# Row inverses on VectorE, thirteen early tiles, b_out by a product with ones, and a last layer in halves

**Trace summary.** The page is one execution under the profiler, slowest core; times in us unless marked ns, Lnnn a source line. Parts: engine busy times, 40 slices in busy tenths (PEclk is TensorE's granted clock), DMA queues, the critical chain, the costliest instruction groups (busy, mean ns, idle before and its releaser), DMA issues.

```text
span 2197.2 us, 27492 instructions; the slowest of 8 cores (2185.9 to 2197.2 us)
## 1 busy us (share of the span) xinstructions
PE 1734.9 (79%) x7336; PEld 615.6 (28%) x7336; DVE 1640.8 (75%) x1718; ACT 2010.6 (92%) x1758; POOL 1965.7 (89%) x612
## 2 busy tenths in 40 slices
PE   5878888788877877788877877788878878777778
PEld 2322222222222222222222222222222222222234
DVE  6657787777777787777777787777777687777685
ACT  4589999999999999999999999999999999999821
POOL 4369999999999999999999999999999999999950
PEclk9979999999999999999999999999999899999999
DMA  8400101010010101010000001010100006100121
GB/s 242 122 13 1 25 1 25 0 25 1 6 20 1 25 1 25 1 25 1 16 10 11 15 1 25 1 25 1 25 1 12 4 1 186 50 1 1 49 87 77
DMA packets 16450, 63.57 MB, mean 29 GB/s; under 512 B 3120, under 2 KB 3504, under 8 KB 15152
## 3 DMA queue, kind: packets, MB, share of 16 engines
q1 hardware_dynamic: 13088, 49.75, 7.6%
q0 software_dynamic: 3216, 12.06, 3.2%
HBM read 50.93 MB, written 8.39 MB: 27 GB/s over the span
## 4 chain that ended last, share of the span: by engine, by line
ACT 42%; PE 28%; issue 14%; DVE 13%; POOL 1%; DMA 1%; ACTq 1%; DVEq 0%; SPq 0%; POOLq 0%
ACT yr L736 24%; ACT yr L747 15%; DVE yr L592 12%; PE pS L355 10%; PE pp L294 5%; PE pA L448 5%; PE pp L304 3%; PE pp L517 2%; ACT sE L762 1%; PE pS L492 1%; DMA xst<-x 1%; POOL wr L833 1%; PE pA L304 1%; PE pS L315 1%; ACTq L731 0%
## 5 line engine op out<-in xcount | busy, mean ns | idle before, releaser
L833 POOL TENSOR_TENSOR wr<-yr 128x2048 bf16<-128x2048 f32 x512 | 1838.5, 3599 | 86.3 <-ACT yr L747 76.8
L592 DVE SCALAR_TENSOR_TENSOR yr<-yr,pS 128x1024 f32<-128x1024 f32 x1024 | 1206.3, 1218 | 476.1 <-ACT yr L736 474.8
L736 ACT ACTIVATE yr<-pS 128x1024 f32<-128x1024 f32 x1024 | 1016.2, 1065 | 36.2 <-PE pS L355 33.7
L747 ACT ACTIVATE yr<-yr 128x2048 f32<-128x2048 f32 x512 | 1003.1, 1959 | 0.0
L355 PE MATMUL pS<-Qh,Kh 68*128 68x512 bf16 x2048 | 623.5, 386 | 401.8 <-DVE yr L592 393.0
L448 PE MATMUL pA<-wr,Vs 128*128 128x512 bf16 x2048 | 708.7, 387 | 2.8 <-POOL wr L833 2.8
L355 PEld LDWEIGHTS pS<-Qh,Kh 68*128 68x128 bf16 x2048 | 141.3, 97 | 810.7 <-issue 801.8
L448 PEld LDWEIGHTS pA<-wr,Vs 128*128 128x128 bf16 x2048 | 191.0, 97 | 323.9 <-issue 127.2
L294 PE MATMUL pp<-XnT,Wkq 128*128 128x512 bf16 x768 | 229.4, 388 | 3.2 <-ACT XnT L720 3.2
L294 PE MATMUL pp<-XnT,Wvg 128*128 128x512 bf16 x768 | 222.9, 379 | 0.9 <-ACT Vs L705 0.9
L294 PEld LDWEIGHTS pp<-XnT,Wkq 128*128 128x128 bf16 x768 | 75.4, 99 | 97.4 <-issue 14.1
(11 more groups left out here) (63 smaller groups left out, 793.1 us busy)
## 6 DMA issues: line engine op xcount, KB each, us to landing
xst<-x SPq DMA_DIRECT2D x32, 512.0 KB, 5.8
xt<-x SPq DMA_DIRECT2D x16, 512.0 KB, 7.5
y<-xt SPq DMA_DIRECT2D x16, 512.0 KB, 2.6
Kh<-st SPq DMA_DIRECT2D x14, 512.0 KB
Wkq<-w_kq POOLq DMA_DIRECT2D x8, 512.0 KB, 5.2
Wvg<-w_vg POOLq DMA_DIRECT2D x8, 512.0 KB, 5.1
wffn<-w_ffn SPq DMA_DIRECT2D x1, 4096.0 KB, 34.1
Qh<-st SPq DMA_DIRECT2D x14, 256.0 KB
```

What stands on the lines that cost most here:

```text
L592: vector.scalar_tensor_tensor(out=yr[:, o:o + 1024], in0=yr[:, o:o + 1024], scalar=0.5 / EPS, in1=pS[u % 2][:], op0=ALU.add, op1=ALU.mult) ...
L736: scalar.activation(out=yr[:, o:o + 1024], in_=pS[u % 2][:], func=AF.Abs_reciprocal_sqrt).then_inc(s_p1, 1)
L747: scalar.activation(out=yr[:, o:o + 2048], in_=yr[:, o:o + 2048], func=AF.Abs_reciprocal_sqrt, bias=EPS * EPS, scale=2.0 * EPS).then_inc(s ...
L833: gpsimd.tensor_tensor(out=wr[b % YB][:], in0=yr[:, o:o + 2048], in1=yr[:, o:o + 2048], op=ALU.mult).then_inc(s_sq, 1)
```

**Timings so far.**

| | before |
|---|---|
| median of 3 runs | 2198.3 us (2197.94 to 2200.68) |
| profiled execution's own time | 2198.7 us |
| its span on the slowest core | 2197.2 us (all cores 2185.9 to 2197.2) |
| granted TensorE clock, mean of that core | 0.971 of full speed |
| busy: ScalarE, GpSimd, TensorE, VectorE | 92%, 89%, 79%, 75% |
| VectorE in the middle: two seconds, an evacuation | 2.35 us, 0.74 us |
| VectorE in the tail per tile: add, two half statistics, their sum, normalise, two half adds | 1.21, 2 x 0.69, 0.21, 1.23, 2 x 0.69 us |
| ScalarE in the tail per tile: copy of the turned tile | 1.03 us |
| last product of the last accumulator ends; first add of the tail starts | 2078.9 us; 2083.5 us |

**Task.**

```python
def attn(X):                       # 16 heads, 64 columns each of Q, K, V, G
    Q, K, V, G = split(X @ W_in + b_in)
    W = (EPS + cdist(Q, K)) ** -2
    W = W / (EPS + W.sum(-1, keepdims=True))
    return (G * (W @ V)) @ W_out + b_out

x = x + attn(layernorm(x))         # x: (4, 4096, 1024)
x = x + layernorm(x) @ sign(weight).T
```

**Modification.** The row sums, on all 64 partitions of a quarter alike, go through a 32x32 turn on VectorE, so that 16 columns hold all 512; EPS is added and the reciprocal taken there; a second turn of these columns, read 32 times over, spreads them again. One product replaces two. ScalarE no longer computes a row inverse. In the last pair of heads 13 tiles instead of 10 are projected ahead, from four places earlier, and a product of a row of ones with `b_out` closes each group; GpSimd adds `b_out` for the last three tiles alone. `x` and the last layer's weights are loaded at other places in the order. In the tail the last layer runs in halves with the next tile's turns between them, and VectorE's adds are reordered.

```diff
-NEARLY = 10
+NEARLY = 13
-    EARLY0 = 14
+    EARLY0 = 10
...
+        sync.dma_start(out=boutb[:], in_=bout_h).then_inc(s_bo, 16)
         for t in range(NEARLY):
             if t == 7:
+                sync.dma_start(out=wffn[:], in_=wffn_h).then_inc(s_wf, 16)
                 sync.wait_ge(s_av, UPP * (NPAIR - 1))
+            if t == 10:
+                sync.wait_ge(s_S, UPP * (NPAIR - 1) + 64)
...
-                                  start=(p == 0), stop=(p == NPAIR - 2))
+                                  start=(p == 0), stop=False)
             if step == 3:
-                i.then_inc(s_pm, 1)
+                tensor.matmul(ppb[g % 2], onerow[:], boutb[0:1, half * 512:(half + 1) * 512],
+                              start=False, stop=True).then_inc(s_pm, 1)
...
         out_proj(0)
         out_proj(1)
+        transpose_x(0)
+        out_proj(2)
         for t in range(NTO):
-            transpose_x(t)
-            if t + 2 < NTO:
-                out_proj(t + 2)
-            ffn(t)
+            ffn(t, 0)
+            if t + 1 < NTO:
+                transpose_x(t + 1)
+            ffn(t, 1)
+            if t + 3 < NTO:
+                out_proj(t + 3)
...
+        def sums_turned(n):
+            a0 = 64 * ((n // 4) % 2)
+            r0 = 64 - a0
+            vector.wait_ge(s_av, 16 * n + 16)
+            if n >= 1:
+                vector.wait_ge(s_n, 5 * n)
+            vector.transpose(out=sE[a0:a0 + 64, :], in_=pA[n % 2][r0:r0 + 64, :]).then_inc(s_n, 1)
+            vector.wait_ge(s_n, 5 * n + 1)
+            vector.tensor_scalar(out=rinv[a0:a0 + 64, :],
+                                 in0=sE[a0:a0 + 64, :].rearrange("p (j c) -> p j c", c=32)[:, :, 0],
+                                 scalar1=EPS, scalar2=None, op0=ALU.add).then_inc(s_n, 1)
+            vector.wait_ge(s_n, 5 * n + 2)
+            vector.reciprocal(out=rinv[a0:a0 + 64, :], in_=rinv[a0:a0 + 64, :]).then_inc(s_n, 1)
+        def inverse_spread(n):
+            a0 = 64 * ((n // 4) % 2)
+            vector.wait_ge(s_n, 5 * n + 3)
+            vector.transpose(out=sE[a0:a0 + 64, :].rearrange("p (j c) -> p j c", c=32),
+                             in_=rinv[a0:a0 + 64, :].unsqueeze(2).to_broadcast([64, 16, 32])).then_inc(s_n, 1)
+        def scale_sums(n):
+            a0 = 64 * ((n // 4) % 2)
+            acc = pA[n % 2][a0:a0 + 64, :]
+            vector.wait_ge(s_n, 5 * n + 4)
+            vector.tensor_tensor(out=acc, in0=acc, in1=sE[a0:a0 + 64, :], op=ALU.mult).then_inc(s_n, 1)
...
             k = b - 9 - LAGB
-            if k >= 0 and k % 8 in (0, 2, 4) and k // 8 < NACC:
-                normalise(k // 8, (k % 8) // 2)
+            n = k // 8
+            if k >= 0 and n < NACC:
+                if k % 8 == 0:
+                    sums_turned(n)
+                elif k % 8 == 2:
+                    inverse_spread(n)
+                elif k % 8 == 3:
+                    scale_sums(n)
+                elif k % 8 == 4:
+                    gate(n)
...
+        for t in range(NTO + 2):
+            if t < NTO:
+                residual(t)
+            if t >= 2:
+                add_ffn(t - 2, 0)
+            if t < NTO:
+                stats(t)
+            if t >= 2:
+                add_ffn(t - 2, 1)
+            if t < NTO:
+                norm2(t)
...
-        def row_inverse(n):
-            hp = (n // 4) % 2
-            a0, r0 = 64 * hp, 64 * (1 - hp)
-            prev = n - 1 if n % 4 else n - 5
-            scalar.wait_ge(s_av, 16 * n + 16)
-            if prev >= 0:
-                scalar.wait_ge(s_n, 2 * prev + 2)
-            scalar.activation(out=sE[a0:a0 + 64, :], in_=pA[n % 2][r0:r0 + 64, :], func=AF.Abs_reciprocal_sqrt,
-                              bias=EPS).then_inc(s_se, 1)
...
-        for t in range(NTO):
+        for t in range(NEARLY, NTO):
             gpsimd.wait_ge(s_xt[t], 16)
-            if t < NEARLY:
-                gpsimd.wait_ge(s_pe, 2 * t + 2)
             gpsimd.tensor_tensor(out=xt[t][:], in0=xt[t][:], in1=boutb[:], op=ALU.add).then_inc(s_xb, 1)
```

More of the change, by code:

```diff
@@ L101, in build_nc @@
     hl = at("hl", [24, 1024], BF16, o_sq)
+    onerow = at("onerow", [1, 128], F32, o_sq)
     sE = at("sE", [128, 512], F32, o_se)
@@ L119, in build_nc @@
     rs = [at(f"rs{i}", [128, 1], F32, o_lns + 64 + 32 * i) for i in range(2)]
+    rinv = at("rinv", [128, 16], F32, o_lns)
     woutb = at("woutb", [128, NCH * D], BF16, o_xnt)
@@ L125, in build_nc @@
     xt_home = ([o_st + 4096 * i for i in range(3)] + [o_xnt + 53248 + 4096 * i for i in range(3)] + [o_w + 4096]
-               + [o_v[0] + 4096 * i for i in range(3)] + [o_v[1] + 4096 * i for i in range(3)]
-               + [o_k[0], o_k[0] + 4096, o_k[1]])
+               + [o_v[0] + 4096 * i for i in range(3)] + [o_k[0], o_k[0] + 4096, o_q[0]]
+               + [o_v[1] + 4096 * i for i in range(3)])
     xt = [at(f"xt{i}", [128, D], F32, xt_home[i]) for i in range(NTO)]
@@ L148, in build_nc @@
     s_zero = sem("zero_set")
+    s_one = sem("onerow_set")
     s_bn = sem("bn")
@@ L173, in build_nc @@
     s_av = sem("av")
-    s_se = sem("rowinv")
     s_n = sem("normalised")
@@ L274, in sync_prog @@
         sync.wait_ge(s_kq[1], KQ0 + 96 * (NPAIR - 1))
+        sync.dma_start(out=boutb[:], in_=bout_h).then_inc(s_bo, 16)
         for t in range(NEARLY):
             if t == 7:
+                sync.dma_start(out=wffn[:], in_=wffn_h).then_inc(s_wf, 16)
                 sync.wait_ge(s_av, UPP * (NPAIR - 1))
+            if t == 10:
+                sync.wait_ge(s_S, UPP * (NPAIR - 1) + 64)
             sync.dma_start(out=xt[t][:], in_=x_h[t * 128:(t + 1) * 128, :]).then_inc(s_xt[t], 16)
-        sync.dma_start(out=boutb[:], in_=bout_h).then_inc(s_bo, 16)
-        sync.dma_start(out=wffn[:], in_=wffn_h).then_inc(s_wf, 16)
         sync.wait_ge(s_S, NU)
@@ L403, in early_outproj @@
                 tensor.wait_ge(s_v, 8 * (NPAIR - 1))
+                tensor.wait_ge(s_bo, 16)
+                tensor.wait_ge(s_one, 1)
                 if g >= 2:
@@ L505, in transpose_x, with ffn @@
             i.then_inc(s_pt2, 1)
-        def ffn(t):
-            tensor.wait_ge(s_x2t, t + 1)
-            if t == 0:
+        def ffn(t, half):
+            if half == 0:
+                tensor.wait_ge(s_x2t, t + 1)
+            if t == 0 and half == 0:
                 tensor.wait_ge(s_sg, NCH)
[L511 to L520, removed]
+                tensor.wait_ge(s_pe, 2 * NEARLY)
+            if t >= 1:
+                tensor.wait_ge(s_y, 2 * t - 1 + half)
+            for c in range(NCH):
+                i = tensor.matmul(ppb[half], xn2T[t % 2][:, c * 128:(c + 1) * 128],
+                                  sgn[c][:, half * 512:(half + 1) * 512],
+                                  start=(c == 0), stop=(c == NCH - 1))
+            i.then_inc(s_f, 1)
         out_proj(0)
         out_proj(1)
+        transpose_x(0)
+        out_proj(2)
         for t in range(NTO):
-            transpose_x(t)
-            if t + 2 < NTO:
-                out_proj(t + 2)
-            ffn(t)
+            ffn(t, 0)
[4 more added lines that the diff above has]
+                out_proj(t + 3)
     def vector_prog(vector):
@@ L611, in splice, with gate @@
                 hi_lo(q, ppb[0], HILO.index(j))
-        def normalise(n, step):
+        def sums_turned(n):
[21 more added lines that the diff above has]
+            vector.tensor_tensor(out=acc, in0=acc, in1=sE[a0:a0 + 64, :], op=ALU.mult).then_inc(s_n, 1)
+        def gate(n):
             h, qc = n // 4, n % 4
@@ L616, in normalise @@
             acc = pA[n % 2][a0:a0 + 64, :]
[L617 to L627, removed]
+            gated = Hp[h // 2][a0:a0 + 64, qc * 512:(qc + 1) * 512]
+            vector.wait_ge(s_n, 5 * n + 5)
+            vector.wait_ge(s_e0, GPP) if h < 2 else vector.wait_ge(s_ppf, GPP * (h // 2))
+            vector.tensor_tensor(out=gated, in0=acc, in1=gated, op=ALU.mult).then_inc(s_h, 1)
         def add_early(g):
@@ L639, in vector_prog @@
                 second(2 * b + 1)
+            if b == NB - BPP + 3:
+                vector.wait_ge(s_kq[0], KQ0 + 96 * (NPAIR - 1))
+                vector.wait_ge(s_kq[1], KQ0 + 96 * (NPAIR - 1))
+                vector.memset(onerow[:], 1.0).then_inc(s_one, 1)
             if b < NB - BPP:
@@ L644, in vector_prog, with residual @@
             k = b - 9 - LAGB
-            if k >= 0 and k % 8 in (0, 2, 4) and k // 8 < NACC:
-                normalise(k // 8, (k % 8) // 2)
+            n = k // 8
[8 more added lines that the diff above has]
+                    gate(n)
+        def residual(t):
+            vector.wait_ge(s_o, t + 1)
+            if t >= NEARLY:
+                vector.wait_ge(s_xb, t - NEARLY + 1)
+            else:
+                vector.wait_ge(s_pe, 2 * t + 2)
+            vector.tensor_tensor(out=xt[t][:], in0=pS[t % 2][:], in1=xt[t][:], op=ALU.add).then_inc(s_x1, 1)
         def stats(t):
-            vector.wait_ge(s_o, t + 1)
-            vector.wait_ge(s_xb, t + 1)
```

(12 more changed lines are left out.)

**Outcome.** The edit cost 11.3% of the run time.

The kernel takes 2446.0 us (median of 4 runs, 2445.2 to 2458.1) against 2199.5 before: ratio 1.113, 95% interval 1.1105 to 1.1156. It is 11% slower; 2143 us was forecast. The profiled execution is the longest of the four, 2458.1 us, with a span of 2456.4 on its slowest core. In it the granted TensorE clock was 0.80 to 0.81 on the slowest core's die and 0.90 on the other; in the other three it was 0.90 on both.

A forecast was written before the change was run, and what follows sets the result against it. The prediction took ScalarE and GpSimd as level in the middle and TensorE as binding the tail. From 2198.3 us it took 41 for the middle and 14 for the tail: 2143 us, 8 times in 10 between 2128 and 2164.

The forecast's parts named there:

- The sum for the middle: Long middle stage: 49 us from removing 64 row inverses, 8 us taken back, so 41 us less.
- the two small operations behind the turn: VectorE, each block of 512 queries in the middle: estimated at 0.4 us with their waits.
- The turn: VectorE in the middle: 0.7 us for a turn, two turns for each block of 512 queries.
- strongest way to the other side: Middle: turns delay seconds, scores and firsts by 1.7 us per block; 2244 us in all; slower given 0.05.
- 64 row inverses: ScalarE in the middle: each costs 0.76 us that GpSimd can't hide; removing them saves 49 us.
- 8 given back: Middle: 8 us taken back for VectorE's nearly filled pairs and the products with ones on TensorE.
- The tail: After the middle, bound by TensorE: three tiles fewer (9 us) and halves hiding a copy, together 14 us less.

**Why the prediction was wrong.**

**The main cause.** The kernel took 2446.0 us, not the 2143 forecast, because of one small operation. The addition of EPS to the turned row sums (64x16, fp32) has source and destination in SBUF. It never ran beside GpSimd, which squares almost without a break, 3.60 us at a time: 63 of 64 additions end 24 to 37 ns after a GpSimd instruction ends, and they take 3.53 us in the mean; the 64th, with GpSimd idle, took 0.17. With its destination in PSUM, and nothing else changed but the place from which the reciprocal reads the sum, it took 0.19 us everywhere and the kernel 2132.9 us, 3.1% less than before the change. The Trainium skill, SBUF — State Buffer, section "Who interferes with whom", has a rule for it: a `tensor_scalar` between SBUF operands can take a mode that uses a pair of ports shared with GpSimd, and whichever engine comes second is blocked for the other's whole instruction. The Trainium skill, VectorE: DVE Perf Modes, section "Why PSUM operands drop a tier", adds that an operand in PSUM rules that mode out. With these rules the trace agrees, 3.53 us against 0.19, except that in seven of 64 places the wait outlasted the instruction that was running.

**The step that failed.** The sum for the middle put the two small operations behind the turn, the addition and the reciprocal, at 0.4 us per accumulator with their waits. The turn was put at 0.7 us and took 0.71, and the reciprocal took 0.25. But from the end of the turn to the end of the reciprocal 4.0 us passed in the mean of the 64 places (at one of them from 1007.85 to 1011.83), ten times the 0.4; with the destination of the addition in PSUM it was 0.66. The estimate names no row and leaves out what runs on GpSimd. The trace before had the hint, in the one operation of this kind in the tail, VectorE's normalising from SBUF to SBUF: the five that ran while GpSimd added `b_out` took 1.55 to 2.82 us, the eleven after it 0.81. The figure used for it, 1.23 us, is the mean of these. In the timelines of the kernel before (start us, us; VectorE first, then GpSimd beside the first of its two rows):

```profile
2086.87 1.81 DVE L662 TENSOR_SCALAR xn<-xt,mv,rs 128x1024 bf16<-128x1024 f32 x1 [0.40 <-ACT rs L785]
...
2120.43 0.81 DVE L662 TENSOR_SCALAR xn<-xt,mv,rs 128x1024 bf16<-128x1024 f32 x1 [0.53 <-ACT rs L785]
```

```profile
2085.77 14.80 POOL L860 TENSOR_TENSOR xt<-xt,boutb 128x1024 f32<-128x1024 f32 x6
```

**Why 3.3 us cost 4.9.** The additions took 225.7 us in all against 12 with the destination in PSUM, 214 us or 3.3 per accumulator too much. The kernel lost 313 us against that one, 4.9 per accumulator. The prediction had named this road as its strongest way to the other side: turns that delay the seconds, the scores and the firsts, at 1.7 us per accumulator and 2244 us in all. The delay was longer, and its price was more than its length. In the 5.2 us of one pause TensorE does 1.43 us of work, then runs at a granted clock of 0.56 for some 7 us; ScalarE idles 3.30 us for the pause and 1.40 us more for scores behind it, 4.7 us together. Over the whole kernel GpSimd idles 350.2 us before its squares and 38.2 with the addition in PSUM: the difference, 312 us, is the loss. Work of VectorE's own at that place, 3.3 us of further turns in the kernel with the addition in PSUM, cost 305 us at clocks of 0.90. The lower clock came and went with the pauses: it was back at 0.98 with them gone. What it costs was not isolated. The two dies, at 0.80 and 0.90, took 2448.6 and 2441.6 us, but on the second the additions also took 12 to 20 us longer in all.

**What was right.** The row inverses on ScalarE were worth removing. The forecast for the middle was 49 us for 64 row inverses at 0.76 us, less 8 given back for VectorE's extra work and TensorE's products with ones, 41 in all. With the addition in PSUM the last weighted product ends at 2029.5 us instead of 2070.4 on the median of the eight cores, 41 us earlier. With the row inverses back on ScalarE and the rest of the change kept (2178.4 us in all) it ends at 2075.0: the inverses are worth 45 us, and the rest of the change costs the middle 5. The tail was put at 14 us: from that product to the end it takes 98.9 us instead of 118.3 on the median core, 19 less. Together 55 us were forecast and 67 came in the kernel's time (2199.5 to 2132.9): 60 us on the median core, and some 6 because the slowest core, which sets the time, lay 8 us behind the median before and 1.5 with the addition in PSUM. The forecast has no term for that last part.

**What to carry to other kernels.**

Before an operation is moved to VectorE beside a busy GpSimd, look at where its operands lie and not only at its size: here a 64x16 addition from SBUF to SBUF waited out whole GpSimd instructions, and a destination in PSUM freed it. In a loop that goes round several engines, price a pause at more than its length, and look at the clock at which TensorE comes back; here 3.3 us became 4.8 to 4.9. In a profile, a mean far above the least of the same shape (3527 against 171 ns) can be a wait inside the instruction: compare its ends with those of the other engines.

**What the runs showed of the hardware.**

- A waiting VectorE instruction doesn't always get in when GpSimd's current one ends. In seven of 64 places on the profiled core (6 to 11 on the others) the addition was passed over at one to three ends and waited 6.99 to 9.04 us, and up to 9.78 us with one small addition added to the kernel before. Most of these lie where GpSimd goes straight on from a square over a square of K to two further squares. At each of the 18 ends at which it was passed over on that core, GpSimd's next instruction had begun 31 to 50 ns before the end; wherever the next one began 21 ns or more after the end, the addition got in. In eight places it got in although the next had begun, so this is a sign and no rule; what decides was not tried.
- A reciprocal of the same 64x16 elements, SBUF to SBUF, did not wait: 0.24 to 0.25 us in all 64 places. A turn of 64x512 with source and destination in SBUF took 0.69 to 0.71 us in all 64.
- Behind a pause of VectorE of 3.3 us that left TensorE little work (1.43 us in 5.2), the granted clock was about half for the following 7 us. With 64 such waits in the kernel the mean fell from 0.98 to 0.90, and on one die of the profiled execution to 0.80, where the clock between the pauses was 0.81 and not 1.00.
